# Regrouping the TensorE order of two head-ordered attentions: transposed scores in runs of two halves, value products in runs of two quarters

## The chip, the cores and the metric

The kernel runs on one core of a Trainium2 chip. The metric is the device time of one execution in microseconds (us), as the median of several runs. TensorE runs at one of two clock levels, 1.2 or 2.4 GHz; the profile calls 2.4 GHz a granted clock of 1.00 and 1.2 GHz one of 0.50.

## What is computed

Two layers of a post-norm transformer decoder over 8 sequences of 224 tokens, width 512, 16 heads of 32. Each layer has a self-attention, a cross-attention and a mixture of experts. Only two of the six parts touch the change. They are plain softmax attentions with long key lists:

```
# layer 0, cross-attention: 224 queries against 750 context rows
scores = jnp.einsum('nqhd,nkhd->nhqk', q, k) / jnp.sqrt(jnp.float32(EMBED))
attn = jax.nn.softmax(scores, axis=-1)
out = jnp.einsum('nhqk,nkhd->nqhd', attn, v).reshape(N, L, EMBED)
...
# layer 1, attention over two past states of 1024 rows each
rscores = jnp.einsum('bhsd,pbhtd->pbhst', rq, rk) * SCALE
rattn = jax.nn.softmax(rscores, axis=-1)
rctx = jnp.einsum('pbhst,pbhtd->pbhsd', rattn, rv)
```

The softmax subtracts each query's maximum over the keys before the exponential.

## The kernel before

The program is a row of some twenty stages, one after the other, with a barrier between them. Two of them are calls of `long_attention` (L1280): `xat0` (8 sequences, 750 keys, 6 key tiles of 125) and `rec1` (two past states, 1024 keys, 8 key tiles of 128). The trace calls their tiles `xat_...` and `rec_...`.

The work of `long_attention` goes by pairs of heads. A pair n covers two heads (i = 0 and 1) and all 224 queries; `xat0` has 64 pairs, `rec1` 128. Four pairs make one turn of the loop (`GB` = 2 groups of four heads), and all engines run the same loop. For each pair there are five kinds of TensorE work:

- `scores(n, j)`, j = 0 to 3 (L1435): head j // 2, half of the queries j % 2. Two matmuls, each over half of the keys, into the one buffer `S` (two PSUM banks). They are only there for the maximum. Each needs the maximum of the piece before it, since `S` is a single buffer.
- `rows_of_max(n, i)` (L1447): two small transposes that bring the negated maxima of head i into two rows, `R`.
- `scores_T(n, j)`, j = 0 to 3 (L1454): the scores again, transposed, keys on the partitions: head j // 2, and key tiles 0 to 3 (c = 0) or the rest (c = 1), c = j % 2, into `ST0` or `ST1`. A tile takes two matmuls, L1465 and L1466; the second brings in the maxima as two more rows of its operand. So a half has 8 matmuls (in `xat0` the second half has 4).
- `values(n, j)`, j = 0 to 3 (L1469): quarter j of the key tiles, for both heads at once: probabilities `PT` against `V` (L1479) and against ones (L1482, the softmax sum), into `O`. These matmuls have 32 columns of weights each, and four of them stand side by side in `O`: heads 0 and 1 of values, heads 0 and 1 of sums.
- Beside them, VectorE takes the maxima (L1560), splits them into two bf16 parts (L1566, L1568), and at odd pairs inverts the sums (L1574, `inverse`) and multiplies (L1580, `normal`). ScalarE takes the exponential from `ST` to `PT` (L1520, `exponential`), copies `R` into the operand `Q` (L1525, `into_stack`) and copies `O` out (L1530, `take_O`). GpSimd sorts `O` and makes `V`; SyncE loads `Q`, `K` and the value rows.

The order on each engine is written out by hand, in one function `body` per engine, and instructions stand in the queue as they are written. In the turn of pair n, TensorE works on three pairs at once: the scores of n + 1, the transposed scores of n and the values of n - 1. The waits that cross engines and matter here: `scores(n, j)` waits for maximum j - 1 (L1441); `scores_T(n, j)` for the exponential that last read its `ST` buffer (L1462), and for c = 0 for `into_stack` of its head (L1461); `values(n, 0)` and `values(n, 1)` for three exponentials of pair n, `values(n, 2)` and `values(n, 3)` for all four (L1475), and `values(n, 0)` for `take_O` of pair n - 1 (L1474); `rows_of_max` for the split maxima and for the copy of `R` before it.

## Time and profile before

| | |
|---|---|
| median of 3 runs | 6091.99 us (6067.34 to 6096.82) |
| the profiled execution | 6095.15 us, its span 6093.6 us |
| TensorE busy | 5255.4 us (86%) |
| VectorE, ScalarE, GpSimd busy | 44%, 31%, 22% |
| `rec1`: 3381 to 4631 us of the span | TensorE 1242 of 1250 us, VectorE 830, ScalarE 605 |
| `xat0`: 804 to 1321 us of the span | TensorE 508 of 517 us, VectorE 337, ScalarE 256 |
| granted clock, mean of the whole span | 0.924 |

The two stages are 1767 us, 29% of the span. Apart from their first 40 us they run at a granted clock of 1.00. TensorE counts as busy there nearly without a break, but its matmuls overlap in the pipeline: each matmul row shows a duration from its start to its modelled end, and the next one starts before that. What a matmul really takes of the engine's time is the distance from its start to the start of the next.

### The profile page before, as it was taken

To read this page: it belongs to the slowest core of one execution; us is meant where nothing else is said; L and a number is where in the kernel's file an instruction comes from. 1 tells how busy PE (TensorE), PEld (TensorE's weight loads), DVE (VectorE), ACT (ScalarE), POOL (GpSimd) and SP (SyncE) were. 2 spreads that over 40 slices of the span, in tenths; PEclk is the share of its full clock that TensorE was granted. 3 is DMA by queue.
4 is the path that set the end of the run, shared out by engine and by line. 5 is a ranking of instruction groups with operands and counts; after the bars stand their busy time and mean duration, and the time that the engine had idled before them with its cause. 6 is when DMAs were issued, how large, how long until landed. Compare 5 with 4: busy or idle time off the path is not lost. (4 is left out here: it accounts for less than half of the span.)

```text
span 6093.6 us, 115896 instructions
## 1 busy us (share of the span) xinstructions
PE 5255.4 (86%) x37854; PEld 3675.7 (60%) x37854; DVE 2653.1 (44%) x5586; ACT 1860.5 (31%) x3748; POOL 1349.5 (22%) x2221
## 2 busy tenths in 40 slices
PE   8699889983899999858988799999997878748995
PEld 6466445542777777645674455555555766627774
DVE  4355556652111111143653566666664545630003
ACT  3255335530111111022531344444443213401111
POOL 1444322223100000023431211111112213531001
PEclk9799989996999999978799899999998988879997
DMA  7899545542221221144642555555554226524444
GB/s 256 242 267 266 169 126 130 130 110 65 94 98 70 98 78 63 65 148 113 122 112 95 142 132 133 133 133 133 134 134 119 86 88 128 130 65 150 156 153 132
DMA packets 725440, 791.81 MB, mean 130 GB/s; under 512 B 278588, under 2 KB 543168, under 8 KB 717072
## 3 DMA queue, kind: packets, MB, share of 16 engines
q1 hardware_dynamic: 655424, 608.19, 37.8%
q0 software_dynamic: 58080, 160.35, 8.8%
q10 hardware_dynamic: 11760, 21.11, 1.0%
q8 instruction: 89, 1.46, 0.1%
q14 instruction: 87, 0.71, 0.0%
HBM read 586.81 MB, written 202.62 MB: 130 GB/s over the span
## 5 line engine op out<-in xcount | busy, mean ns | idle before, releaser
L1560 DVE TENSOR_REDUCE rec_nmax<-rec_S 112x1 f32<-112x1024 f32 x512 | 627.2, 1225 | 392.8 <-PE rec_S L1443 384.1
L2495 PE MATMUL exp_ring<-exp_hT,exp_w 128*128 128x280 f32 x3072 | 731.8, 400 | 12.7 <-DVE exp_hT L2556 7.9
L2480 PE MATMUL exp_ring<-exp_xT,exp_w 128*128 128x280 f32 x3072 | 732.3, 401 | 4.5 <-DVE exp_o L2572 3.4
L2495 PEld LDWEIGHTS exp_ring<-exp_hT,exp_w 128*128 128x128 f32 x3072 | 581.2, 190 | 158.2 <-DVE exp_hT L2556 9.9
L2480 PEld LDWEIGHTS exp_ring<-exp_xT,exp_w 128*128 128x128 f32 x3072 | 585.2, 191 | 147.5 <-issue 4.5
L1520 ACT ACTIVATE rec_PT<-rec_ST 128x896 f32<-128x896 f32 x512 | 469.5, 917 | 426.2 <-PE rec_ST L1466 426.2
L1479 PE MATMUL rec_O<-rec_PT,rec_V 128*32 128x224 f32 x4096 | 487.0, 359 | 0.6 <-ACT rec_W L1530 0.6
L1482 PE MATMUL rec_O<-rec_PT,rec_ones 128*32 128x224 f32 x4096 | 487.0, 359 | 0.0
L1465 PE MATMUL rec_ST<-rec_Q,rec_K 96*128 96x224 bf16 x2048 | 440.5, 262 | 0.0
L1466 PE MATMUL rec_ST<-rec_Q,rec_K 98*128 98x224 bf16 x2048 | 439.0, 261 | 0.0
L1443 PE MATMUL rec_S<-rec_K,rec_Q 96*112 96x512 bf16 x1024 | 330.4, 404 | 5.1 <-DVE rec_nmax L1560 5.1
L2538 ACT ACTIVATE exp_hT<-exp_ring 128x280 f32<-128x280 f32 x256 | 103.5, 404 | 724.3 <-PE exp_ring L2480 724.3
L2556 DVE TENSOR_TENSOR exp_hT<-exp_hT 128x280 f32<-128x280 f32 x256 | 115.3, 450 | 445.3 <-ACT exp_hT L2538 445.3
L1560 DVE TENSOR_REDUCE xat_nmax<-xat_S 112x1 f32<-112x750 f32 x256 | 238.7, 932 | 160.5 <-PE xat_S L1443 158.9
L1479 PEld LDWEIGHTS rec_O<-rec_PT,rec_V 128*32 128x32 f32 x4096 | 194.0, 109 | 156.7 <-issue 96.2
L2437 POOL DMA_INDIRECT exp_xg<-scr_x,exp_idx x64 | 60.8, 949 | 1010.8 <-PE exp_turned L2459 970.4
L2564 DVE TENSOR_SCALAR exp_oT<-exp_ring,exp_b 128x280 f32<-128x280 f32 x32 | 16.3, 509 | 551.0 <-PE exp_ring L2495 551.0
L1400 POOL COPY rec_val<-rec_W 64x224 f32<-64x224 f32 x128 | 47.1, 368 | 911.8 <-ACT rec_W L1530 911.8
L1520 ACT ACTIVATE xat_PT<-xat_ST 125x896 f32<-125x896 f32 (+1 forms) x256 | 187.2, 731 | 179.0 <-PE xat_ST L1466 178.9
L2566 DVE COPY exp_oT<-exp_ring 128x280 f32<-128x280 f32 x64 | 28.8, 450 | 481.7 <-PE exp_ring L2495 481.7
L1465 PEld LDWEIGHTS rec_ST<-rec_Q,rec_K 96*128 96x128 bf16 x2048 | 201.6, 98 | 51.0 <-issue 1.7
L458 PE MATMUL qkv_back<-qkv_yT,qkv_fw 128*128 128x224 f32 x1024 | 202.1, 359 | 31.0 <-DMA qkv_tw<-in_wv 18.3
(375 smaller groups left out, 9953.5 us busy)
## 6 DMA issues: line engine op xcount, KB each, us to landing
exp_w<-in_w SPq DMA_DIRECT2D x64, 1024.0 KB, 9.1
rec_K<-scr_pk_h SPq DMA_DIRECT2D x192, 256.0 KB, 4.4
exp_w<-in_fc SPq DMA_DIRECT2D x32, 1024.0 KB, 8.7
exp_w<-in_pj SPq DMA_DIRECT2D x32, 1024.0 KB, 13.5
rec_K<-scr_pk_m SPq DMA_DIRECT2D x128, 256.0 KB, 4.2
rec_rows<-scr_pv SPq DMA_DIRECT2D x64, 512.0 KB
xat_K<-scr_ck_h SPq DMA_DIRECT2D x96, 187.5 KB, 3.5
rec_K<-scr_pk_l SPq DMA_DIRECT2D x64, 256.0 KB, 5.2
```

The lines of the kernel that those rows point to most:

```text
L458: ins = nc.tensor.matmul(bank[:, :cols], lhsT, src[:, k, col * cols:(col + 1) * cols], start=(k == 0 or not whole), stop=(k == C - 1 or no ...
L1443: ins = nc.tensor.matmul(S[:, s, 0:ncb], Q[u][0][0:96, h, a * TP:(a + 1) * TP], K[u][0][0:96, h, s * ncb:(s + 1) * ncb], start=True, stop= ...
L1465: nc.tensor.matmul(dst, K[u][0][0:96, h, t * kt:(t + 1) * kt], Q[u][0][0:96, h, :], start=True, stop=False)
L1466: ins = nc.tensor.matmul(dst, K[u][1][0:98, h, t * kt:(t + 1) * kt], Q[u][1][0:98, h, :], start=False, stop=True)
L1479: nc.tensor.matmul(O[32 * i:32 * i + 32, 0:T], V[u][:, t, 2 * (n % 2) + i, :], PT[n % 2][i][:, t, :], start=(t == 0), stop=(t == nt - 1), ...
L1482: ins = nc.tensor.matmul(O[64 + 32 * i:96 + 32 * i, 0:T], ones[:, :], PT[n % 2][i][:, t, :], start=(t == 0), stop=(t == nt - 1), skip_grou ...
L1520: nc.scalar.activation(dst, ST[c][:, 0:len(ts) // 2, 0:2 * T], ACT.Exp).then_inc(exp_done.sem, 1)
L1560: nc.vector.tensor_reduce(nmax[i][:, a:a + 1], S[:, :, 0:ncb], mybir.AxisListType.XY, ALU.max, negate=True).then_inc(max_done.sem, 1)
L2480: ins = nc.tensor.matmul(bank[:, :hc], w1s[:, c, f * 128:(f + 1) * 128], xT[:, c, s * hc:(s + 1) * hc], start=(c == 0), stop=(c == C - 1))
L2495: ins = nc.tensor.matmul(bank[:, :hc], w2s[:, f, c * 128:(c + 1) * 128], hT[:, f, s * hc:(s + 1) * hc], start=(f == 0), stop=(f == FC - 1))
L2538: nc.scalar.activation(hT[:, f, s * hc:(s + 1) * hc], bank[:, :hc], ACT.Relu).then_inc(act_out.sem, 1)
L2556: nc.vector.tensor_tensor(dst, dst, dst, ALU.mult).then_inc(squared.sem, 1)
```

## The change

Two functions `body` of `long_attention` write the same instructions in another order. No instruction, buffer or wait is added or taken out. For TensorE the four quarters of a pair's turn (scores, transposed half, value quarter) become two halves (scores, both transposed halves of one head, scores, row transposes, two value quarters). For ScalarE the exponential of a half now stands ahead of `into_stack` and not behind it.

```
             def body(it, first, last):
                 have = ok(first, last)
                 for n in pairs(last):
-                    for j in range(4):
+                    for i in range(2):
                         if have(n + 1):
-                            scores(it, n + 1, j)
-                        if j == 1 and have(n):
-                            rows_of_max(it, n, 1)
-                        if j == 3 and have(n + 1):
-                            rows_of_max(it, n + 1, 0)
+                            scores(it, n + 1, 2 * i)
                         if have(n):
-                            scores_T(it, n, j)
+                            scores_T(it, n, 2 * i)
+                            scores_T(it, n, 2 * i + 1)
+                        if have(n + 1):
+                            scores(it, n + 1, 2 * i + 1)
+                        if have(n + i):
+                            rows_of_max(it, n + i, 1 - i)
                         if have(n - 1):
-                            values(it, n - 1, j)
+                            values(it, n - 1, 2 * i)
+                            values(it, n - 1, 2 * i + 1)
...
                     for j in range(4):
                         if j == 0 and have(n - 2):
                             take_O(it, n - 2)
+                        if have(n):
+                            exponential(it, n, j)
                         if j == 1 and have(n):
                             into_stack(it, n, 1)
                         if j == 3 and have(n + 1):
                             into_stack(it, n + 1, 0)
-                        if have(n):
-                            exponential(it, n, j)
```

On TensorE, in the loop of `rec1`, this is the place between the end of one transposed half and the next in the kernel before. `ISA` and `REGISTER_ALU` are what a wait leaves in the queue; `x2` is two instructions in a row, the two heads or the two key halves.

```order
L1466 MATMUL rec_ST<-rec_Q,rec_K 128x224
L1474 ISA
L1479 MATMUL rec_O<-rec_PT,rec_V 32x224 x2
L1482 MATMUL rec_O<-rec_PT,rec_ones 32x224 x2
L1479 MATMUL rec_O<-rec_PT,rec_V 32x224 x2
L1482 MATMUL rec_O<-rec_PT,rec_ones 32x224 x2
L1441 REGISTER_ALU
L1443 MATMUL rec_S<-rec_K,rec_Q 112x512 x2
L1448 REGISTER_ALU
L1451 MATMUL rec_R<-rec_identb,rec_shift 2x112 x2
L1462 REGISTER_ALU
L1465 MATMUL rec_ST<-rec_Q,rec_K 128x224
```

And the same place now, behind the second transposed half of the head:

```order
L1466 MATMUL rec_ST<-rec_Q,rec_K 128x224
L1441 REGISTER_ALU
L1443 MATMUL rec_S<-rec_K,rec_Q 112x512 x2
L1448 REGISTER_ALU
L1451 MATMUL rec_R<-rec_identb,rec_shift 2x112 x2
L1474 ISA
L1479 MATMUL rec_O<-rec_PT,rec_V 32x224 x2
L1482 MATMUL rec_O<-rec_PT,rec_ones 32x224 x2
L1479 MATMUL rec_O<-rec_PT,rec_V 32x224 x2
L1482 MATMUL rec_O<-rec_PT,rec_ones 32x224 x2
L1479 MATMUL rec_O<-rec_PT,rec_V 32x224 x2
L1482 MATMUL rec_O<-rec_PT,rec_ones 32x224 x2
```

The scores piece now follows the transposed scores directly, the row transposes are followed by value products, and these come in one run of four key tiles.

On ScalarE, in the same loop, one pair's turn before, from the copy of `O`:

```order
L1530 ACTIVATE rec_W<-rec_O 128x224
L1515 REGISTER_ALU
L1520 ACTIVATE rec_PT<-rec_ST 128x896
L1524 REGISTER_ALU
L1525 ACTIVATE rec_Q<-rec_R 2x224
L1515 REGISTER_ALU
L1520 ACTIVATE rec_PT<-rec_ST 128x896
L1515 REGISTER_ALU
L1520 ACTIVATE rec_PT<-rec_ST 128x896
L1524 REGISTER_ALU
L1525 ACTIVATE rec_Q<-rec_R 2x224
```

and now (the lines of the changed file are two further down):

```order
L1532 ACTIVATE rec_W<-rec_O 128x224
L1517 REGISTER_ALU
L1522 ACTIVATE rec_PT<-rec_ST 128x896
L1517 REGISTER_ALU
L1522 ACTIVATE rec_PT<-rec_ST 128x896
L1526 REGISTER_ALU
L1527 ACTIVATE rec_Q<-rec_R 2x224
L1517 REGISTER_ALU
L1522 ACTIVATE rec_PT<-rec_ST 128x896
```

The copy into `Q` now stands behind the second exponential of its half-turn.

## Rows read from the trace of the kernel before

**Rows 1.** The page's costliest groups: VectorE's maxima of both stages.

```profile
L1560 DVE TENSOR_REDUCE rec_nmax<-rec_S 112x1 f32<-112x1024 f32 x512 | 627.2, 1225 | 392.8 <-PE rec_S L1443 384.1
...
L1560 DVE TENSOR_REDUCE xat_nmax<-xat_S 112x1 f32<-112x750 f32 x256 | 238.7, 932 | 160.5 <-PE xat_S L1443 158.9
```

**Rows 2.** Timeline of TensorE in `rec1`: start, duration, line, operation; one half-turn.

```profile
4001.42 0.64 PE L1443 MATMUL rec_S<-rec_K,rec_Q 96*112 96x512 bf16 x2
...
4001.90 0.26 PE L1465 MATMUL rec_ST<-rec_Q,rec_K 96*128 96x224 bf16 x1
...
4002.59 0.26 PE L1466 MATMUL rec_ST<-rec_Q,rec_K 98*128 98x224 bf16 x1
4002.78 0.38 PE L1479 MATMUL rec_O<-rec_PT,rec_V 128*32 128x224 f32 x2
...
4003.37 0.36 PE L1479 MATMUL rec_O<-rec_PT,rec_V 128*32 128x224 f32 x2
...
4003.67 0.64 PE L1443 MATMUL rec_S<-rec_K,rec_Q 96*112 96x512 bf16 x2
4004.24 0.26 PE L1451 MATMUL rec_R<-rec_identb,rec_shift 112*2 112x112 bf16 x2
...
4005.32 0.38 PE L1479 MATMUL rec_O<-rec_PT,rec_V 128*32 128x224 f32 x2
...
4006.21 0.64 PE L1443 MATMUL rec_S<-rec_K,rec_Q 96*112 96x512 bf16 x2
```

**Rows 3.** Timeline of TensorE at the end of `rec1`, where scores have run out.

```profile
4620.81 0.36 PE L1479 MATMUL rec_O<-rec_PT,rec_V 128*32 128x224 f32 x2
...
4621.02 0.26 PE L1451 MATMUL rec_R<-rec_identb,rec_shift 112*2 112x112 bf16 x2
...
4628.52 0.39 PE L1479 MATMUL rec_O<-rec_PT,rec_V 128*32 128x224 f32 x2
...
4628.72 0.39 PE L1479 MATMUL rec_O<-rec_PT,rec_V 128*32 128x224 f32 x2
```

**Rows 4.** Timeline at the start of `rec1`, TensorE at 1.2 GHz.

```profile
3391.60 1.23 DVE L1560 TENSOR_REDUCE rec_nmax<-rec_S 112x1 f32<-112x1024 f32 x1 [9.27 <-PE rec_S L1443]
...
3392.88 0.64 PE L1443 MATMUL rec_S<-rec_K,rec_Q 96*112 96x512 bf16 x2 [1.39 <-DVE rec_nmax L1560]
...
3404.81 0.39 PE L1466 MATMUL rec_ST<-rec_Q,rec_K 98*128 98x224 bf16 x1
...
3405.00 1.06 PE L1443 MATMUL rec_S<-rec_K,rec_Q 96*112 96x512 bf16 x2
```

**Rows 5.** Timeline of VectorE: one maximum in `rec1`, two in `xat0` at an odd pair.

```profile
4002.10 1.23 DVE L1560 TENSOR_REDUCE rec_nmax<-rec_S 112x1 f32<-112x1024 f32 x1 [0.91 <-PE rec_S L1443]
```

```profile
1057.52 0.94 DVE L1560 TENSOR_REDUCE xat_nmax<-xat_S 112x1 f32<-112x750 f32 x1
...
1059.55 0.88 DVE L1560 TENSOR_REDUCE xat_nmax<-xat_S 112x1 f32<-112x750 f32 x1
```

**Rows 6.** Timeline of ScalarE in the half-turn of Rows 2.

```profile
4002.88 0.92 ACT L1520 ACTIVATE rec_PT<-rec_ST 128x896 f32<-128x896 f32 x1 [1.33 <-PE rec_ST L1466]
...
4004.53 0.35 ACT L1525 ACTIVATE rec_Q<-rec_R 2x224 bf16<-2x224 bf16 x1 [0.74 <-PE rec_R L1451]
```

**Rows 7.** Timeline of `xat0`: one pair's turn.

```profile
1050.98 0.53 PE L1443 MATMUL xat_S<-xat_K,xat_Q 96*112 96x375 bf16 x2
...
1051.35 0.26 PE L1465 MATMUL xat_ST<-xat_Q,xat_K 96*125 96x224 bf16 x1
...
1051.55 0.94 DVE L1560 TENSOR_REDUCE xat_nmax<-xat_S 112x1 f32<-112x750 f32 x1 [0.35 <-PE xat_S L1443]
```

```profile
1058.65 0.53 PE L1443 MATMUL xat_S<-xat_K,xat_Q 96*112 96x375 bf16 x2
```

**Rows 8.** Windows: stretch, length, busy time per engine, granted clock, DMA; `att1`, `rec1`.

```profile
2900.00:2950.00 50.00, 50.00 (x264) 34.54 (x263) 28.03 (x45) 22.44 (x39) 18.54 (x49) 0.50 0.68 131
```

```profile
3410.00:3420.00 10.00, 10.00 (x87) 5.32 (x84) 4.22 (x8) 4.02 (x5) 0.00 (x0) 0.77 0.01 2
```

## The prediction, made before the changed kernel had run

> **What bounds the kernel now.** I read the page first. TensorE is the busiest engine, and the two stages that the change touches are 1767 us of the span. In the table of these stages TensorE is busy 1242 of 1250 us in `rec1` and 508 of 517 us in `xat0`, and the waits say the same: VectorE's maxima wait for TensorE's scores for 384.1 us of `rec1` in total [rows 1], so VectorE is not late. But a busy TensorE says little here, because matmuls overlap. The useful view is the timeline, read from start to start. In one half-turn of `rec1` [rows 2] the eight transposed matmuls start 4001.90 to 4002.59, seven steps of 0.099 us, without any gap. The next row, a value product, starts 0.19 us after the last of them, not 0.10: 0.09 us are lost. From there four steps (one step is four products side by side) take 0.89 us up to the next scores at 4003.67. The last step starts at 4003.37, so the scores come 0.30 us behind it, where a step takes 0.19 to 0.20 (the last two of [rows 3]): 0.11 us are lost again. From scores to transposed scores takes 0.48 us [rows 2], from scores to row transposes 0.57: another 0.09.
>
> So time is lost whenever TensorE goes between full-width work (scores and transposed scores, weights 112 or 128 columns wide) and narrow work (value products 32 wide, row transposes 2 wide), and not otherwise. Two places in the trace support "not otherwise". At the end of the stage a row transpose follows a value product at 4621.02, 0.21 us after 4620.81: the step itself and some 0.02 [rows 3]. At the start, scores follow a transposed matmul after 0.19 us [rows 4], which is one step at 1.2 GHz (twice 0.099). That it is the wait written ahead of the value products which costs the gap is unlikely: in the last rows of group 3 one call of `values` ends and the next begins, with a step of 0.20.
>
> The Trainium skill gives this a name: TensorEngine Tiling (Array Packing), section Key Properties, says that changing the tiling mode drains TensorE, while another tile of the same mode does not. The four distances above agree with it.
>
> **What the change does to TensorE in `rec1`.** A half-turn is now 4001.42 to 4006.21, 4.79 us [rows 2]; it has seven changes of work, six of them between wide and narrow: into values twice, out of values twice, into and out of the row transposes. Afterwards it reads scores, 16 transposed matmuls, scores, row transposes, 8 value steps, with one way in and one way out. Step by step:
> - scores to the first transposed matmul: 0.48 [rows 2];
> - 16 transposed matmuls of 0.099: 1.58;
> - scores to row transposes: 0.57 before. Here the weights of the scores can be loaded while the last transposed matmul runs. What that gives I bound by columns: two matmuls of 512 columns are 512/224 of 0.099 each, 0.45, so 0.03 of the 0.48 was weight load; I take 0.54;
> - row transposes to values: not in the trace. Two transposes of 112 columns are one step of 0.10; from below nothing more, from above the 0.09 of every other change. Nearest is the reverse order, product to row transpose, with 0.02 [rows 3]: I take 0.12, with 0.21 as the upper end;
> - 8 value steps and the way out: 0.89 for four [rows 2], and four more of 0.19: 1.65.
>
> The sum is 4.37 us, 0.42 less than 4.79. `rec1` has 512 maxima [rows 1], four per pair, so 128 pairs and 256 half-turns; some four at each end are not full. 252 x 0.42 = 106 us.
>
> **What else could be late in `rec1`.** The second scores of a half wait for the maximum of the first. A maximum starts 0.68 us after its scores (4001.42 to 4002.10 [rows 2, 5]), takes 1.225 [rows 1], and scores start 0.05 after it ends (3391.60 + 1.23 to 3392.88 [rows 4]): 1.96 us. TensorE gets there at 0.48 + 1.58 = 2.06. That is covered by 0.10 us, where it had 0.29 before (2.25). ScalarE: the transposed halves end at about 1.27 and 2.06; an exponential starts 0.29 after the start of the last matmul (4002.59 to 4002.88 [rows 2, 6]), so at 1.46, and the second follows at about 2.4 and ends at 3.3. The moved copy (0.35 [rows 6]) then ends at 3.7. The next transposed half needs it at 4.37 + 0.48 = 4.85. Exponential and `take_O` come earlier than `values` needs them by more than a microsecond. SyncE's loads of `Q` and `K` are released by the last transposed half of a group, which now stands further from the end of the turn; they get more time, not less. GpSimd gets the same `O` at the end of the turn. These moves I cost at nothing.
>
> **`xat0`.** A pair's turn is 1050.98 to 1058.65, 7.67 us [rows 7]. Per head there are 12 transposed matmuls (8 and 4), values have 4 key tiles in the first half-turn and 2 in the second, and scores to transposed scores is 0.37 [rows 7]. Now TensorE gets to the second scores at 0.37 + 12 x 0.099 = 1.56, and the maximum allows 0.57 (1050.98 to 1051.55 [rows 7]) + 0.94 + 0.05 = 1.56: a tie, no cover left. First half-turn: 1.56, scores 0.37 + 0.09, row transposes 0.12, values 1.65: 3.79. Second: 1.56 + 0.46 + 0.12 + 0.89 = 3.03, but the next scores wait for the maximum, 1.56 + 1.56 = 3.12. A pair is 6.91. At an odd pair VectorE also inverts the sums: from one maximum to the next 2.03 us [rows 5]. The last maximum of the pair starts at about 2.18, the next can start only at 4.21 and ends at 5.15; the scores that need it would have started at 3.17 + 1.56 = 4.73 and start at 5.20, and with 0.05 for the earlier delay that is 0.52 us per two pairs. Two pairs are 14.34 instead of 15.34: 1.00 us. With 64 pairs (256 maxima [rows 1]), 31 times: 31 us.
>
> **The sum.** 106 + 31 = 137 us. The profiled execution took 6095.15 us and becomes 5958; the median is 3 us below it, so I predict 5955 us, 2.2% faster. The first 15 to 35 us of each stage, at 1.2 GHz, I leave as they are. If the weight load is hidden more fully and VectorE in `xat0` waits less than I say, 25 us more are gained: 5930.
>
> **Rivals.**
> - *Row transposes to values pays the full change.* 0.09 x 252 = 23 us in `rec1`; in `xat0` the second half-turn has 0.09 of waiting to absorb it, the first has not: 62 x 0.09 = 6. The time is 5984. For it: every change in the steady stage costs 0.09. Against: the reverse step, 0.02. By the skill's rule (same page and section) the two are of one mode if the 2-wide transposes count as the same column tiling as the 32-wide products, and the step is free. No row shows it in this order.
> - *Any change of operand shape costs, so transposed scores to scores pays too.* 0.09 + the 0.03 of weight load, 252 times, and some 15 us in `xat0`: 45 us less gain, 6000. Against it stands the row at 1.2 GHz [rows 4], and scores to transposed scores, which has no gap at 2.4 GHz.
> - *The gaps come back as waits.* `S` is a single buffer, and its chain is scores, maximum, scores. If a maximum starts 0.1 us later than now, or reading slows it, every half-turn of `rec1` begins to wait; to eat all 137 us it must be over 0.5 us late per half-turn. Nothing in the trace shows a maximum of more than 1.23 us. The time would be that of now, 6092.
> - *The clock, which ends slower.* In another attention stage of this kernel, `att1`, TensorE is busy 50 of 50 us and yet stays at a granted clock of 0.50 [rows 8]. So busy time alone doesn't hold 2.4 GHz. In `rec1` the clock rose only after the first value products had run; the window 3410 to 3420 shows 0.77 [rows 8]. The change puts these products twice as far apart. If in a stretch of the stages the clock now stays at 1.2 GHz, a half-turn of 4.37 becomes about 8.5, 4.1 us more, and 137 / 4.1 = 33 half-turns, some 285 us at the low level, undo the whole gain. A third of `rec1`, 85 half-turns, would give 5955 + 349 = 6304 us. Against it: the steady stages have 1.00 throughout, the array rests less than before, and the value runs are longer. The skill has a rule that speaks for it: TensorE: Matmul & The Clock Gate, section A second HAM failure mode: psum-queue depth-cycling, says that short idle times between groups of matmuls can make the clock go back and forth. The half-microsecond waits that I forecast in `xat0`, one in 14 us, would be such idle times; the trace of before has none in the steady stage.
> - *The change does not do what it says.* The order in the built program shows that it does, on both engines.
>
> **How the numbers follow.** The forecast, 5930 to 5970, has 0.65. The first rival has 0.15, the second 0.08, waits that eat everything 0.05, the clock 0.05; the last 0.02 is for more gain than I count. The range 5925 to 6000 leaves out a little over one in ten. A measurement of this kernel tells about 0.5% (30 us) from no change; faster than that are the forecast, the first two rivals and the rest, 0.90; within it 0.05; slower 0.05.
>
> **What the profile of the changed kernel would show.** A half-turn of `rec1` of 4.37 us from scores to scores, with 2.06 us between its two scores (1.96 would mean no cover at all, more would mean VectorE is late); scores 0.10 after the last transposed matmul; values 0.12 after the row transposes (0.21: the first rival); two pairs of `xat0` in 14.3 us, with waits for the maximum behind the odd pair; maxima, exponentials and copies as long as before; granted clock 1.00 in both stages. `rec1` shorter by about 106 us and `xat0` by 31, all other stages equal. A clock under 1.00 beyond the first 40 us, or a half-turn over 4.6 us, would prove me wrong.

## The result, and the profile of the changed kernel

| | before | changed |
|---|---|---|
| median | 6086.72 us (4 runs) | 5919.39 us (4 runs, 5889.84 to 5954.97) |
| ratio | | 0.9727, 95% interval 0.9683 to 0.977 |
| the profiled execution | 6095.15 us | 5889.84 us |
| `rec1`, first to last score piece | 3390.7 to 4616.8: 1226.1 us | 3318.2 to 4413.5: 1095.3 us |
| `xat0`, first to last score piece | 817.0 to 1310.1: 493.1 us | 815.9 to 1270.9: 455.0 us |

The change makes the kernel 2.7% faster. I had forecast 5955 us and a range from 5925; the median lies 6 us below that range. The two stages give 131 us (forecast 106) and 38 us (forecast 31), together 169, and the medians differ by 167. So the direction and the places are right, and the gain is a fifth larger than the sum.

One half-turn of `rec1` in the changed kernel, the timeline of TensorE from one first score piece to the next, beside [rows 2] (columns: start, duration, engine, line, operation, output and inputs):

```profile
3902.29 0.64 PE L1443 MATMUL rec_S<-rec_K,rec_Q 96*112 96x512 bf16 x2
3902.77 0.26 PE L1465 MATMUL rec_ST<-rec_Q,rec_K 96*128 96x224 bf16 x1
...
3904.24 0.26 PE L1466 MATMUL rec_ST<-rec_Q,rec_K 98*128 98x224 bf16 x1
3904.34 0.59 PE L1443 MATMUL rec_S<-rec_K,rec_Q 96*112 96x512 bf16 x2
3904.87 0.21 PE L1451 MATMUL rec_R<-rec_identb,rec_shift 112*2 112x112 bf16 x1
3904.87 0.38 PE L1479 MATMUL rec_O<-rec_PT,rec_V 128*32 128x224 f32 x2
3904.89 0.38 PE L1482 MATMUL rec_O<-rec_PT,rec_ones 128*32 128x224 f32 x1
3904.91 0.21 PE L1451 MATMUL rec_R<-rec_identb,rec_shift 112*2 112x112 bf16 x1
3904.96 0.35 PE L1482 MATMUL rec_O<-rec_PT,rec_ones 128*32 128x224 f32 x1
...
3906.22 0.36 PE L1479 MATMUL rec_O<-rec_PT,rec_V 128*32 128x224 f32 x2
3906.23 0.41 PE L1482 MATMUL rec_O<-rec_PT,rec_ones 128*32 128x224 f32 x2
3906.57 0.42 PE L1443 MATMUL rec_S<-rec_K,rec_Q 96*112 96x512 bf16 x1
```

It takes 4.28 us where [rows 2] shows 4.79, and 256 times 0.51 is the 131 us. To be seen in it: the second score piece follows the last transposed matmul after 0.10 us, with no gap. The row transposes and the first value products start in the same moment, 3904.87. Four products of a step stand in four groups of 32 columns of the array, and only one of them is held up: three start at 3904.87 to 3904.89, the fourth at 3904.96, behind the second transpose at 3904.91. By the order of issue the fourth is the ones product in columns 96 to 127, and the transposes stand in columns 96 and 97 (`R[96:98]`). The way out, from the last step at 3906.22 to the scores, is 0.35, where it was 0.30.

The groups of the page, and the two maxima beside [rows 1] (behind the first bar busy time and mean ns of one, behind the second the engine's idle time ahead of them and what ended it), then windows from the first to the last score piece of `xat0` and of `rec1` (stretch, its length, busy time of TensorE's matmuls, of its weight loads, of VectorE, ScalarE and GpSimd, granted clock, share of the DMA engines, GB/s):

```profile
L1562 DVE TENSOR_REDUCE rec_nmax<-rec_S 112x1 f32<-112x1024 f32 x512 | 624.7, 1220 | 269.7 <-PE rec_S L1443 268.5
...
L1443 PE MATMUL rec_S<-rec_K,rec_Q 96*112 96x512 bf16 x1024 | 318.1, 392 | 7.5 <-DVE rec_nmax L1562 7.5
...
L1562 DVE TENSOR_REDUCE xat_nmax<-xat_S 112x1 f32<-112x750 f32 x256 | 237.0, 926 | 126.9 <-PE xat_S L1443 126.9
```

```profile
816.00:1270.90 454.90, 435.90 (x5237) 317.74 (x5235) 328.40 (x599) 236.60 (x439) 87.64 (x184) 0.98 0.57 136
3318.20:4413.50 1095.30, 1087.82 (x13629) 820.81 (x13627) 817.21 (x1207) 571.06 (x886) 240.06 (x376) 1.00 0.64 147
```

A maximum lasts as long as before, VectorE still waits for TensorE and not the reverse (7.5 us of TensorE's idle time in all of `rec1`, at its ends), and the mean granted clock is 1.00 in `rec1` and 0.98 in `xat0`. Both stages start at the low level, as before: in stretches of 10 us from its first score piece `rec1` has 0.68, 0.81 and then 1.00, where the kernel before has 0.68, 0.50, 0.80 and then 1.00. The stage's work is the same; TensorE's breaks are fewer.

`xat0` in the changed kernel, the timeline's score pieces over two pairs, and VectorE where they wait:

```profile
1050.10 0.53 PE L1443 MATMUL xat_S<-xat_K,xat_Q 96*112 96x375 bf16 x2
...
1051.66 0.53 PE L1443 MATMUL xat_S<-xat_K,xat_Q 96*112 96x375 bf16 x2
1052.28 0.89 DVE L1562 TENSOR_REDUCE xat_nmax<-xat_S 112x1 f32<-112x750 f32 x1
...
1052.72 0.36 PE L1479 MATMUL xat_O<-xat_PT,xat_V 125*32 125x224 f32 x2
...
1053.22 0.53 PE L1443 MATMUL xat_S<-xat_K,xat_Q 96*112 96x375 bf16 x2
1053.49 0.85 DVE L1576 RECIPROCAL xat_inv<-xat_tot 128x112 f32<-128x112 f32 x1
1054.26 0.88 DVE L1562 TENSOR_REDUCE xat_nmax<-xat_S 112x1 f32<-112x750 f32 x1
```

```profile
1055.18 0.53 PE L1443 MATMUL xat_S<-xat_K,xat_Q 96*112 96x375 bf16 x2 [0.26 <-DVE xat_nmax L1562]
...
1057.35 0.53 PE L1443 MATMUL xat_S<-xat_K,xat_Q 96*112 96x375 bf16 x2
...
1060.47 0.53 PE L1443 MATMUL xat_S<-xat_K,xat_Q 96*112 96x375 bf16 x2
...
1064.24 0.53 PE L1443 MATMUL xat_S<-xat_K,xat_Q 96*112 96x375 bf16 x2
```

Two pairs are 14.14 us, made of 3.12 (1050.10 to 1053.22), 4.13 (to 1057.35), 3.12 and 3.77. The 4.13 holds a wait that the 3.77 has not: the reciprocal at 1053.49 stands ahead of the maximum, which starts at 1054.26, and the scores wait for that. It costs 0.36 us net. The short half-turn waits too: its next scores come 0.50 us after the start of the last value step (1052.72 to 1053.22), where `rec1`, which doesn't wait, has 0.35.

### The profile page after: what moved, and what is told of

Read it like the earlier page. It is cut to its first block and busy times, and to the rows that moved or that the text cites. A ratio compares the mean times of both kernels' runs of the same rounds, so it can differ in the third digit from the quotient of the medians.

```text
span 5888.3 us, 115896 instructions
## 1 busy us (share of the span) xinstructions
PE 5023.7 (85%) x37854; PEld 3795.5 (64%) x37854; DVE 2639.2 (45%) x5586; ACT 1818.7 (31%) x3748; POOL 1334.7 (23%) x2221
## 5 line engine op out<-in xcount | busy, mean ns | idle before, releaser
L2497 PE MATMUL exp_ring<-exp_hT,exp_w 128*128 128x280 f32 x3072 | 731.8, 400 | 12.7 <-DVE exp_hT L2558 7.9
L1522 ACT ACTIVATE rec_PT<-rec_ST 128x896 f32<-128x896 f32 x512 | 442.0, 915 | 399.0 <-PE rec_ST L1466 399.0
L1482 PE MATMUL rec_O<-rec_PT,rec_ones 128*32 128x224 f32 x4096 | 448.8, 354 | 0.0
L1479 PE MATMUL rec_O<-rec_PT,rec_V 128*32 128x224 f32 x4096 | 436.9, 355 | 0.6 <-ACT rec_W L1532 0.6
L1466 PE MATMUL rec_ST<-rec_Q,rec_K 98*128 98x224 bf16 x2048 | 420.6, 260 | 0.0
L1465 PE MATMUL rec_ST<-rec_Q,rec_K 96*128 96x224 bf16 x2048 | 419.9, 260 | 0.0
L1443 PE MATMUL rec_S<-rec_K,rec_Q 96*112 96x512 bf16 x1024 | 318.1, 392 | 7.5 <-DVE rec_nmax L1562 7.5
L1482 PEld LDWEIGHTS rec_O<-rec_PT,rec_ones 128*32 128x32 f32 x4096 | 299.1, 109 | 0.0
L1522 ACT ACTIVATE xat_PT<-xat_ST 125x896 f32<-125x896 f32 (+1 forms) x256 | 173.1, 728 | 205.2 <-PE xat_ST L1466 205.2
L1479 PEld LDWEIGHTS rec_O<-rec_PT,rec_V 128*32 128x32 f32 x4096 | 216.6, 109 | 20.5 <-issue 1.2
```

The costliest lines, as they stand in the source:

```text
L1443: ins = nc.tensor.matmul(S[:, s, 0:ncb], Q[u][0][0:96, h, a * TP:(a + 1) * TP], K[u][0][0:96, h, s * ncb:(s + 1) * ncb], start=True, stop= ...
L1465: nc.tensor.matmul(dst, K[u][0][0:96, h, t * kt:(t + 1) * kt], Q[u][0][0:96, h, :], start=True, stop=False)
L1466: ins = nc.tensor.matmul(dst, K[u][1][0:98, h, t * kt:(t + 1) * kt], Q[u][1][0:98, h, :], start=False, stop=True)
L1479: nc.tensor.matmul(O[32 * i:32 * i + 32, 0:T], V[u][:, t, 2 * (n % 2) + i, :], PT[n % 2][i][:, t, :], start=(t == 0), stop=(t == nt - 1), ...
L1482: ins = nc.tensor.matmul(O[64 + 32 * i:96 + 32 * i, 0:T], ones[:, :], PT[n % 2][i][:, t, :], start=(t == 0), stop=(t == nt - 1), skip_grou ...
L1522: nc.scalar.activation(dst, ST[c][:, 0:len(ts) // 2, 0:2 * T], ACT.Exp).then_inc(exp_done.sem, 1)
```

## The experiments

All compute the whole result. Without other mention, a number of a stage is the time from its first to its last score piece, in one profiled execution.

**Each engine's edit alone.** In the first kernel TensorE has the new order and ScalarE the old; in the second it is the reverse. The edit of the first, against the changed kernel:

```
                         if j == 0 and have(n - 2):
                             take_O(it, n - 2)
-                        if have(n):
-                            exponential(it, n, j)
                         if j == 1 and have(n):
                             into_stack(it, n, 1)
                         if j == 3 and have(n + 1):
                             into_stack(it, n + 1, 0)
+                        if have(n):
+                            exponential(it, n, j)
```

> TensorE in the new order, ScalarE in the old one (the copy into the operand ahead of the second exponential). Stage length is read from the first to the last scores row of the rec stage: 1226 us before, 1095 us in the changed kernel; in the xat stage 493 and 455 us. Theory (TensorE's order is the whole change, the ScalarE edit has nothing behind it): the second exponential comes about 0.6 us later in each half-turn and is still 1 us ahead of its reader: rec 1095 +-4 us, xat 455 +-3 us, half-turn 4.28 us. Rival (both edits are needed): TensorE waits for exponentials, half-turn over 4.4 us, rec over 1125 us.

> ScalarE in the new order, TensorE in the old one. Theory: with quarters of 2.25 and 2.54 us the copy now ends about 3.05 us after the quarter's scores, while the next head's transposed half wants it at 3.02: a wait of about 0.1 us in each half-turn of rec (4.79 becomes 4.85 to 4.9, rec 1226 becomes 1245 to 1255 us), and 0.15 us per pair of xat (493 becomes 500 to 505). So alone it costs 20 to 35 us. Rival (the ScalarE edit brings part of the gain by itself): both stages shorter than 1226 and 493 us.

Measured: with TensorE's edit alone 5904.97 us, `rec1` 1094.6 and `xat0` 456.4, as in the changed kernel. With ScalarE's edit alone 6134.78 (the kernel before took 6089.9 on that chip), `rec1` 1260.8, `xat0` 512.4. The whole gain is TensorE's. ScalarE's edit brings nothing with it; alone it harms, more than expected, since in the old order the copy of the maxima then waits behind an exponential. ScalarE's timeline of the second kernel, and TensorE's:

```profile
3900.16 0.92 ACT L1520 ACTIVATE rec_PT<-rec_ST 128x896 f32<-128x896 f32 x1 [1.62 <-PE rec_ST L1466]
3901.10 0.35 ACT L1525 ACTIVATE rec_Q<-rec_R 2x224 bf16<-2x224 bf16 x1
```

```profile
3900.95 0.64 PE L1443 MATMUL rec_S<-rec_K,rec_Q 96*112 96x512 bf16 x2
3901.51 0.27 PE L1465 MATMUL rec_ST<-rec_Q,rec_K 96*128 96x224 bf16 x1
```

The copy ends at 3901.45 and the transposed scores start at 3901.51, 0.56 us behind the scores instead of 0.48.

**Only the row transposes moved.** The old order of quarters, with the row transposes directly ahead of the values.

```
                     for j in range(4):
                         if have(n + 1):
                             scores(it, n + 1, j)
-                        if j == 1 and have(n):
-                            rows_of_max(it, n, 1)
-                        if j == 3 and have(n + 1):
-                            rows_of_max(it, n + 1, 0)
                         if have(n):
                             scores_T(it, n, j)
+                        if j == 1 and have(n):
+                            rows_of_max(it, n, 1)
+                        if j == 3 and have(n + 1):
+                            rows_of_max(it, n + 1, 0)
                         if have(n - 1):
                             values(it, n - 1, j)
```

> The old quarter order on both engines, only the row transposes moved from ahead of the transposed half to behind it, directly ahead of the value products. Theory (changes between wide and narrow work cost 0.1 us, and row transposes run beside the first value products): one way in and one way out less per half-turn, and the transposes themselves hidden: 4.79 - 0.28 = 4.51 us, rec 1226 - 72 = 1154 us (+-6), xat about 493 - 17 = 476 us. Rival A (a narrow 2-wide transpose followed by 32-wide products is a change of mode too): 4.51 + 0.10 to 0.2 = 4.6 to 4.7 us, rec 1180 to 1205. Rival B (what gained was the length of the runs, not the number of changes): 4.79 us, 1226 us.

Measured: 6024.31 us, `rec1` 1164.5, `xat0` 466.1. A half-turn is 4.55 us; the move alone gives 0.24 of the 0.51 (61.6 us over 256 half-turns). TensorE's timeline around it:

```profile
3904.55 0.26 PE L1466 MATMUL rec_ST<-rec_Q,rec_K 98*128 98x224 bf16 x1
3904.73 0.21 PE L1451 MATMUL rec_R<-rec_identb,rec_shift 112*2 112x112 bf16 x1
3904.74 0.38 PE L1479 MATMUL rec_O<-rec_PT,rec_V 128*32 128x224 f32 x2
```

From the last transposed matmul to the narrow work behind it are 0.18 us, whichever narrow work it is, and here the transposes and the products share that way in: they start 0.01 us apart. The expected 1154 counted 0.04 us a half-turn too much for this move.

**The values split again.** The new order, but one value quarter ahead of the second score piece and one behind it.

```
                         if have(n):
                             scores_T(it, n, 2 * i)
                             scores_T(it, n, 2 * i + 1)
+                        if have(n - 1):
+                            values(it, n - 1, 2 * i)
                         if have(n + 1):
                             scores(it, n + 1, 2 * i + 1)
                         if have(n + i):
                             rows_of_max(it, n + i, 1 - i)
                         if have(n - 1):
-                            values(it, n - 1, 2 * i)
                             values(it, n - 1, 2 * i + 1)
```

> The new order with the value products split again: scores, both transposed halves, one quarter of values, scores, row transposes, the other quarter. Theory: one more way into and one more out of narrow work per half-turn than in the changed kernel, 0.09 + 0.11 + 0.05 for the weight load that is no longer hidden: 4.28 + 0.25 = 4.53 us, rec 1095 + 64 = 1159 us (+-8), xat 455 + 10 to 16 us. Rival (the gain comes from the two transposed halves in one run): 4.28 to 4.35 us, rec under 1115 us.

Measured: 6160.83 us, where the kernel before took 6089.9 on that chip; `rec1` 1274.0, `xat0` 502.1. A miss, and my fault: from this second score piece to the next first one there is only one value quarter.

```profile
3900.53 0.64 PE L1443 MATMUL rec_S<-rec_K,rec_Q 96*112 96x512 bf16 x2
...
3901.70 0.36 PE L1479 MATMUL rec_O<-rec_PT,rec_V 128*32 128x224 f32 x2
...
3902.49 0.64 PE L1443 MATMUL rec_S<-rec_K,rec_Q 96*112 96x512 bf16 x2 [0.37 <-DVE rec_nmax L1563]
```

```profile
PE rec_S L1443 <- DVE rec_nmax L1563: 100.2, 257, 1.5
```

The two score pieces stand 1.96 us apart, exactly the chain of the prediction (0.68 + 1.225 + 0.05), while TensorE has 1.52 us of work between them (its last value step starts at 3901.70, and unhindered scores come 0.35 behind such a step). 0.44 us lost 256 times is 112 us, and without it some 1162 would be left (1159 expected). So the price of the shape changes came out as expected, and the wait came on top. So this order fails by the single buffer `S`, and it shows the second condition of the change: both gaps between score pieces must hold 1.96 us. In the changed kernel they hold 2.05 and 2.23.

**One matmul of another shape, in two places.** A full-width matmul that moves 32 columns: once in the middle of each value run, with weights of zero, added to `O`; once between the two halves of the transposed scores, into columns of `ST` that nobody reads. The tile `zeros`, which the first needs, is made once at the start.

```
...
                         if have(n - 1):
                             values(it, n - 1, 2 * i)
+                            nc.tensor.matmul(O[:, 0:32], zeros[:, :], identb[:, 0:32], start=False, stop=False, skip_group_check=True)
                             values(it, n - 1, 2 * i + 1)
```

```
+                if c == 1:
+                    nc.tensor.matmul(ST[c][:, 0, 448:480], identb[:, 0:kt], identb[:, 0:32], start=True, stop=True)
                 for x, t in enumerate(halves[c]):
```

> The changed kernel, with one matmul more in the middle of each run of value products: all 128 rows, all 128 columns of the array, weights of zero, 32 columns moved, added to O. Theory (a change between the transposed scores' or this kind of full-width matmul and the 32-column products costs a fixed 0.09 to 0.11 us each way, which is what the new order saves): two changes more in each half-turn, +0.20 to +0.26 us in 4.28, so the stage of the two early recurrent attentions goes from 1095 to 1146 to 1162 us from first to last scores. Rival (the gain comes from waits and from the number of runs, a change of shape costs nothing): only the matmul's own time, under 0.04 us a half-turn, at most 1105 us. The same matmul inside a run of transposed scores is the control, in a run of its own.

> The changed kernel, with one matmul more between the two halves of each run of transposed scores: full width, 32 columns moved, written to columns of ST that nobody reads. It is the control of the run that has such a matmul among the value products. Both theories: only its own time, 0.02 to 0.05 us in a half-turn of 4.28, so 1095 goes to 1100 to 1108 us. If it costs 0.15 us or more, the price measured in the value products is that of any added matmul and says nothing of the change of shape.

Measured: among the value products `rec1` is 1160.5 (+65.2), among the transposed scores 1101.5 (+6.2). Per half-turn that is 0.255 against 0.024 us: the difference, 0.23, is two changes of shape. The control came out as expected (1100 to 1108), the other at the upper end of its range. TensorE's timeline of the first:

```profile
3901.12 0.36 PE L1480 MATMUL rec_O<-rec_PT,rec_V 128*32 128x224 f32 x2
...
3901.30 0.36 PE L1480 MATMUL rec_O<-rec_PT,rec_V 128*32 128x224 f32 x2
...
3901.66 0.19 PE L1503 MATMUL rec_O<-rec_identb,rec_zeros 128*128 128x32 bf16 x1
3901.78 0.38 PE L1480 MATMUL rec_O<-rec_PT,rec_V 128*32 128x224 f32 x2
```

A step (3901.12 to 3901.30) is 0.18; the step with the added matmul is 0.48. This puts a price on what the prediction read out of gaps alone (0.09 and 0.11).

**Empty instructions.** Two more in TensorE's queue ahead of each score piece and each transposed half.

```
                 pe.wait_ge(max_done.sem, max_done.at(it, n, j))
+                pe.nop(nofuse=True)
+                pe.nop(nofuse=True)
                 for s in range(2):
...
+                pe.nop(nofuse=True)
+                pe.nop(nofuse=True)
                 for x, t in enumerate(halves[c]):
                     dst = ST[c][:, x // 2, x % 2 * T:(x % 2 + 1) * T]
```

> The changed kernel with two more empty instructions in TensorE's queue ahead of each of the two score pieces and of each of the two halves of the transposed scores of a half-turn (eight in all), none at a place where wide and 32-column matmuls meet. Theory (the saving is the change of shape, not the number of breaks in the queue): the stage stays at 1095 +- 4 us. Rival (each break of the queue, by a wait or an empty instruction, costs some 0.05 to 0.1 us and the new order saves because it has fewer): +0.1 to +0.4 us a half-turn, 1120 to 1200 us.

Measured: `rec1` 1098.9. Eight more instructions cost 3.6 us over 256 half-turns, 0.014 each half-turn. The number of breaks in the queue is not what the new order saves. In `xat0`, where scores do wait for a maximum, the same empty instructions cost 12.7 us (467.7): behind a wait that is on the path they aren't hidden.

**The transposes' own columns first.** Inside each step of the value run the ones product in columns 96 to 127 goes first.

```
                 for t in quarter[j]:
-                    for i in range(2):
-                        nc.tensor.matmul(O[32 * i:32 * i + 32, 0:T], V[u][:, t, 2 * (n % 2) + i, :], PT[n % 2][i][:, t, :],
-                                         start=(t == 0), stop=(t == nt - 1), skip_group_check=True)
-                    for i in range(2):
+                    for i in (1, 0):
                         ins = nc.tensor.matmul(O[64 + 32 * i:96 + 32 * i, 0:T], ones[:, :], PT[n % 2][i][:, t, :],
                                                start=(t == 0), stop=(t == nt - 1), skip_group_check=True)
+                    for i in (1, 0):
+                        ins = nc.tensor.matmul(O[32 * i:32 * i + 32, 0:T], V[u][:, t, 2 * (n % 2) + i, :], PT[n % 2][i][:, t, :],
+                                               start=(t == 0), stop=(t == nt - 1), skip_group_check=True)
```

> The changed kernel with the order inside each key tile of the value products turned round: first the ones product of the second head (columns 96 to 127 of the array, those in which the two-column transposes of the maxima stand), then that of the first (64 to 95), then the two value products (32 to 63, 0 to 31). In the changed kernel the transposes and the first value products start in the same moment (3904.87). Theory (they run side by side because they stand in different column groups of the array): now the first product needs the transposes' own group, waits for them, and the half-turn grows by 0.05 to 0.10 us, 1095 to 1108 to 1121 us. Rival (going from transposes to products costs nothing wherever they stand): 1095 +- 4 us.

Measured: `rec1` 1094.6, unchanged; my number fell.

```profile
3901.62 0.21 PE L1451 MATMUL rec_R<-rec_identb,rec_shift 112*2 112x112 bf16 x1
3901.63 0.38 PE L1479 MATMUL rec_O<-rec_PT,rec_ones 128*32 128x224 f32 x1
3901.64 0.38 PE L1482 MATMUL rec_O<-rec_PT,rec_V 128*32 128x224 f32 x2
3901.67 0.21 PE L1451 MATMUL rec_R<-rec_identb,rec_shift 112*2 112x112 bf16 x1
3901.72 0.48 PE L1479 MATMUL rec_O<-rec_PT,rec_ones 128*32 128x224 f32 x2
```

One ones product starts at once and the other 0.05 us behind the second transpose, as in the changed kernel. I read this so: the product in columns 96 to 127 waits for the transposes wherever it stands in its step, and doesn't hold up the other three, even when it is issued ahead of them. Then the test could not tell the two theories apart. That the later one is that of columns 96 to 127 is inferred, since the rows don't name the columns. What the rows do show is that starts leave the order of issue: both transposes are issued ahead of all products, and the second one (3901.67) starts behind three of them (3901.63, 3901.64), as at 3904.91 in the changed kernel.

**The row transposes amid wide work.** The changed kernel with the transposes between the two transposed halves.

```
                             scores_T(it, n, 2 * i)
+                        if have(n + i):
+                            rows_of_max(it, n + i, 1 - i)
+                        if have(n):
                             scores_T(it, n, 2 * i + 1)
                         if have(n + 1):
                             scores(it, n + 1, 2 * i + 1)
-                        if have(n + i):
-                            rows_of_max(it, n + i, 1 - i)
```

> The changed kernel with the two-column transposes of the maxima moved from the seam between score piece and value products into the middle of each run of transposed scores, so that they stand between two full-width matmuls, as they did in the kernel before (between a score piece and transposed scores). Theory (a two-column transpose between wide matmuls costs a change of shape there and back, about 0.25 us, and costs nothing ahead of the value products, where the change has to be paid anyway): +0.24 to +0.27 us a half-turn, from 1095 to 1156 to 1164 us. Rival (the transposes cost their own duration wherever they stand; their free ride beside the first products is worth no more than the 0.1 us that the prediction allowed): +0.05 to +0.12 us, 1108 to 1126 us.

Measured: 5982.44 us, `rec1` 1162.3, +67.0. A half-turn is 4.52 us (3902.64 to 3907.16) and not 4.28: the same two transposes cost 0.24 us more between wide matmuls than ahead of the value products, 61 us in 256 half-turns. That is most of the 67; the start of the stage also stays at the low clock for longer (0.50 in its second and third stretch of 10 us, where the changed kernel has 0.81 and 1.00). Timeline:

```profile
3903.80 0.26 PE L1466 MATMUL rec_ST<-rec_Q,rec_K 98*128 98x224 bf16 x1
3903.99 0.26 PE L1451 MATMUL rec_R<-rec_identb,rec_shift 112*2 112x112 bf16 x2
3904.18 0.27 PE L1465 MATMUL rec_ST<-rec_Q,rec_K 96*128 96x224 bf16 x1
```

0.19 in and 0.19 out, where one step of 0.10 would stand without them: 0.28 for the two transposes in this place, less the 0.05 that they cost in the changed kernel (worked out below). It is not the change of number format that costs: transposes and transposed scores are both bf16 and the gaps are there, while from the bf16 transposes to the f32 products of the changed kernel there is none. The value run behind scores, without transposes at its head, then ends 0.31 after its last step (3906.85 to 3907.16) and not 0.35.

**The wait in `xat0`.** Three ways to be rid of it: reciprocals moved to other places in VectorE's order; key tiles split three and three; both, with the reciprocal in three pieces.

```
-                        if j >= 2 and n % 2 == 1 and have(n - 3):
-                            inverse(it, (n - 3) // 2, j - 2)
-                        if j == 0 and n % 2 == 0 and have(n - 4):
+                        if j == 1 and n % 2 == 1 and have(n - 3):
+                            inverse(it, (n - 3) // 2, 0)
+                        if j == 1 and n % 2 == 0 and have(n - 4):
+                            inverse(it, (n - 4) // 2, 1)
+                        if j == 2 and n % 2 == 0 and have(n - 4):
                             normal(it, (n - 4) // 2)
```

```
-    quarter = [halves[0][:2], halves[0][2:], halves[1][:len(halves[1]) // 2], halves[1][len(halves[1]) // 2:]]
+    quarter = [list(range(a, b)) for a, b in ((0, 2), (2, nt // 2), (nt // 2, nt - 2), (nt - 2, nt))]
```

> The changed kernel with VectorE's reciprocals moved: the first half one score piece earlier (in the odd pair behind the second maximum), the second half into the next even pair behind the second maximum, and the product with the values two pieces later. In the changed kernel both reciprocals (0.85 us each) stand between the last maxima of the odd pair, and TensorE's fourth score piece waits 0.26 to 0.40 us for one in every two pairs of the cross-attention stage. Theory (that wait is VectorE's order alone): the wait goes, 0.26 to 0.40 us x 31, so the stage's 455 us becomes 443 to 448; the recurrent stage stays at 1095 +- 3. Rival (the wait moves to the piece behind the moved reciprocal, since a maximum of 0.88 and a reciprocal of 0.85 are more than the 1.56 us between two pieces less the wake-up): 455 +- 3 or above.

> The changed kernel with the six key tiles of the cross-attention split evenly, three value tiles in each half-turn where the changed kernel has four and two; the recurrent stages, with eight tiles, are the same instructions. Theory (a long half-turn of 3.8 to 4.1 us and a short one of 3.12 us leave VectorE's 0.85 us reciprocals no room in the short one; two equal ones of some 3.46 us do): the wait of 0.26 to 0.40 us per two pairs goes or halves, 455 us becomes 441 to 449. Rival (only the sum of the work counts, the wait stays): 455 +- 3 us.

> Both edits for the cross-attention together: three value tiles in each half-turn, and the reciprocal in three pieces of 76 columns, each behind another maximum. Theory: no score piece waits any more, so two pairs take 4 x 3.46 = 13.8 us where they took 14.14, 455 us becomes 438 to 446, and the whole kernel is 10 to 17 us shorter than the changed one apart from the clock of the self-attention stage. Rival: the third reciprocal's fixed cost brings a new wait, 449 us or more.

Measured: `xat0` 488.2, 438.1 and 472.1 us; `rec1` 1111.4, 1095.4 and 1102.5. The first is worse by 33 us, by neither theory. The waits of VectorE and TensorE in it (us in all, times, longest):

```profile
DVE xat_inv L1576 <- POOL xat_tot L1403: 37.0, 19, 5.1
```

```profile
PE xat_S L1443 <- DVE xat_nmax L1562: 31.8, 32, 2.1
```

One score piece earlier the sums that are to be inverted have not been sorted out by GpSimd. VectorE, whose instructions run in order, waits for them ahead of the next maximum, and TensorE for that: a wait put on VectorE's queue from an engine that I hadn't looked at. The third kernel has the same wait with the same early place. With both edits I had expected 438 to 446. The split three and three, expected at 441 to 449, gives more than that: two pairs take 13.56 us (1051.07 to 1064.63), each half-turn 3.35 but one (3.52), in which the wait behind a reciprocal is still there, 0.17 instead of 0.40. The larger part of its 17 us is the other wait: the short half-turn's scores no longer stand 0.15 us late (0.50 against 0.35 behind the last value step), which over 62 half-turns is 9 us.

**Both in five rounds.** The changed kernel and the split three and three, against the kernel before (6081.58 us).

> The changed kernel once more, in five rounds. Theory (the two touched stages give 169 us, the self-attention stage's clock is chance and falls out of the medians): median ratio 0.970 to 0.974; in the profile the recurrent scores take 1095 +- 2 us and the cross-attention's 455 +- 2, whatever the self-attention's take (187 to 240). Rival (the change also shortens the self-attention stage, by what it does to the clock): ratio 0.967 or less, and the self-attention's scores at 187 to 200 us again.

> The changed kernel with the cross-attention's six key tiles split three and three, in five rounds beside the kernel before and the changed one. In one look its cross-attention scores took 438.1 us instead of 455.0. Theory: those 17 us are there in every run, ratio to the kernel before 0.967 to 0.972, 0.3% below that of the changed kernel, which is about what the spread lets be seen. Rival (the 17 us are lost again where the stage meets its neighbours): the same ratio as the changed kernel within 0.1%.

Measured: the changed kernel 5903.85 us, ratio 0.9722 (0.9686 to 0.9758), `rec1` 1095.4, `xat0` 454.9. The split kernel 5900.16 us, ratio 0.9697 (0.9665 to 0.973), `rec1` 1094.6, `xat0` 439.8. In its stage the split saves 15 us in this profile and 17 in the other; in the whole time the intervals overlap and the medians are 4 us apart, so that it beats the kernel before is measured, that it beats the changed one is not.

## Why the prediction was right, and where it was off

- **What bounds it.** Right. TensorE bounds both stages, and its time is lost at changes between wide and narrow work. The added full-width matmul, the transposes amid wide work and the empty instructions show it: 0.23 us for a change there and back, 0.28 with the transposes' own time, and 0.014 for eight instructions without a change.
- **What a change consists of.** Not settled. In a run of wide matmuls the weight load of each stands a step ahead of it (3904.15 for the matmul at 3904.24); at the change its load starts only with it (3904.86 for 3904.87). So at a change the next weights are not loaded ahead. Whether that alone is the 0.1 us, or the load itself waits until the array is empty, no run here tells apart.

```profile
3904.15 0.10 PEld L1466 LDWEIGHTS rec_ST<-rec_Q,rec_K 98*128 98x128 bf16 x1
...
3904.86 0.09 PEld L1451 LDWEIGHTS rec_R<-rec_identb,rec_shift 112*2 112x2 bf16 x2 [0.39 <-issue]
```

- **Scores, 16 transposed matmuls, scores.** Right: 0.48 and 1.57 (forecast 0.48 and 1.58). Transposed scores to scores is 0.10, so the rival by which any change of operand shape costs is out.
- **Scores to row transposes.** 0.53, forecast 0.54.
- **Row transposes to values: the step that failed.** I took 0.12 us and set 0.10 as the floor ("from below nothing more"), because two transposes of 112 columns are a step of their own. The distance is 0.00: they run beside the first products. The floor took for granted that matmuls of one row of the program follow each other in time, though [rows 2] shows four products side by side. The Trainium skill, TensorEngine Tiling (Array Packing), Key Properties, says that different tiles can execute in parallel; the trace agrees, with transposes and products at 3904.87. I had cited that section for the rival (that the step is free of a change) and did not price its other half, that the transposes' own time goes too.
- **Eight value steps and the way out.** 1.70, forecast 1.65: the way out is 0.35 instead of 0.30. Without transposes at the run's head it is 0.31. So the transposes cost some 0.05 us, at the end of the run and not at its head. The rows show why: the product that was held up at the head stays 0.05 us behind through the whole run, so that the last row of ones products lasts 0.41 us (3906.23) and not 0.36 as before the change. The scores start 0.07 us ahead of that row's end in both kernels (3906.57 and 3906.64; 4003.67 and 4003.74), so the way out itself is unchanged. This gives back 0.05 of the 0.12: in net the forecast was 0.07 us too dear here, 18 of the 25 us; the other 0.02 are the shorter steps ahead of it.

```profile
4003.38 0.36 PE L1482 MATMUL rec_O<-rec_PT,rec_ones 128*32 128x224 f32 x2
```

- **The sum for `rec1`.** 0.48 + 1.57 + 0.53 + 0.00 + 1.70 = 4.28 against 4.37: 0.09 us, some 23 of the 25 us by which the stage came out better.
- **The maximum's cover.** Right: the second scores come 2.05 us after the first and never wait. That 1.96 us is the limit is shown by the order that broke it.
- **ScalarE.** Costed at nothing, and nothing it is, with TensorE's new order.
- **`xat0`.** The short half-turn of 3.12 came as forecast, bound by the maximum. The long one is 3.77 (3.79). The wait behind the reciprocal is 0.36 us net, forecast 0.52. Two pairs are 14.14 and not 14.34: 6 of the 7 us there. The maximum behind the reciprocal lasts 0.88 and not 0.94, the 0.05 that I had added for an earlier delay didn't come, and the half-turn regains 0.04 behind the wait.
- **The clock rival.** Out: 1.00 in `rec1` from 20 us behind its first score piece, and no swing at the waits of `xat0`. What the rival built on, that the clock rose only after the first value products, doesn't hold either: in the changed kernel it rose between 3328.2 and 3338.2 (0.81), and the first value product starts at 3340.10. The Trainium skill's rule on idle times that make the clock go back and forth (TensorE: Matmul & The Clock Gate, section A second HAM failure mode: psum-queue depth-cycling) did not come to bear: waits of 0.26 us, one in every 14 us, left `xat0` at 0.98, as the kernel before had it.
- **The baseline.** 5955 started from 6095.15 and a median 3 us below; the median beside the changed kernel is 6086.72. These 5 us would have moved the low end of the range to 5920, where the result is; the 0.09 us above would have put it well inside.
- **The range.** Its low end left 0.02 for more gain than I count, though the text names 25 us that could come on top (5930). The step that failed kept the range narrow just where the result went: its floor was 0.10; with 0.00 as its lower end, 0.12 x 252 = 30 us more, it would have reached down to about 5900.

## What to carry to other kernels

Price an order of matmuls by its changes of array shape, read from start to start: here 0.23 us for one there and back, and nothing for waits or empty instructions that are off the path. Put small narrow work (two-column transposes) at the head of a run of narrow products, where it costs 0.05 us; amid wide work it costs 0.28 us. Before making runs longer, count what a single buffer's chain needs between its two users (1.96 us here) and ask each engine's queue what it will wait for if an instruction moves up, GpSimd's results too.

## What the runs showed of the hardware that I had not expected

The profiled executions of the two kernels differ by 205 us, and the two stages hold 169 of it. Most of the rest, 34 us, is `att1`, whose instructions nobody touched. Windows from its first to its last score piece, with the columns as above: the kernel before, and the changed one.

```profile
2856.00:3083.00 227.00, 203.89 (x1477) 142.85 (x1476) 149.85 (x246) 124.88 (x215) 101.30 (x263) 0.75 0.61 120
```

```profile
2816.60:3009.50 192.90, 167.16 (x1473) 117.93 (x1471) 149.87 (x246) 124.42 (x214) 100.90 (x262) 0.91 0.71 141
```

It isn't the change: one and the same kernel, the split three and three, has these two windows in two executions, on two chips:

```profile
2801.80:2998.30 196.50, 169.90 (x1472) 119.84 (x1471) 146.61 (x246) 124.28 (x214) 105.34 (x262) 0.90 0.70 138
```

```profile
2802.00:3020.80 218.80, 204.94 (x1472) 143.90 (x1471) 149.77 (x246) 124.03 (x214) 100.91 (x262) 0.74 0.64 124
```

Over all profiles the stage took 187 to 240 us, 190 with ScalarE's edit alone and 240 with only the row transposes moved, though `att1` is the same in both. How long it stays at the low level of the clock (1.2 GHz) differs from one execution to the next, with TensorE busy [rows 8]. The 53 us between these are nearly as much as the 65 us between the lowest and the highest run of the changed kernel, so this stage may well be where the spread comes from, but only one execution of each kernel and chip has a trace. What sets the clock there was not tried and stays open.

At the start of `rec1` the clock differs with the order. In the second stretch of 10 us from the first score piece it is 0.50 in the kernel before, with ScalarE's edit alone, with only the row transposes moved, and with the transposes amid wide work; in the twelve other profiles, all with TensorE's new order, it is 0.80 to 0.88. No forecast had this, and why the clock rises some 10 us earlier in the new order stays open. It is small beside the rest: the 0.51 us of the steady half-turns account for the stage's 131 us within 1 us.
